# Attention and expert layer on one core: value products of two units in one group, probabilities in eight buffers

### What is the reference?

```python
xn = layernorm(x)
# attention: 8 heads of 16, low-rank projections q, k, v of xn
scores = jnp.einsum('bqhd,bkhd->bhqk', q, k) / DH ** 0.5
attn = jax.nn.softmax(scores, axis=-1)
att = jnp.einsum('bhqk,bkhd->bqhd', attn, v)
# feed-forward: h = layernorm(xn) * ln_w + ln_b
routed = sum over experts e: (silu(xe @ gate[e]) * (xe @ up[e])) @ down[e]
#        with xe = h * (sigmoid(max logit) where argmax == e, else 0)
shared = silu(h @ sh_gate) * (h @ sh_up) @ sh_down
out = x + ...            # with the attention and feed-forward branches, as above
```

### What was edited?

The exponentials of a unit go to one of four pairs of buffers instead of one of two; the added four buffers lie in XFT, which the loop doesn't use otherwise. The value products of units u and u+1 (u even) run together in gap 2 of unit u+1, as sixteen matmuls of 512 columns, and no value products run in gap 3 or in the even unit. The amount of arithmetic is the same.

```diff
-        PR = U1[:, 0:4096].rearrange("p (s j n) -> p s j n", s=4, j=2)
+        PRS = [T[:, 0:4096].rearrange("p (s j n) -> p s j n", s=4, j=2) for T in (U1, XFT)]
...
+        def probs(v, hp):
+
+            return PRS[v // 2 % 2][:, (v % 2) * 2 + hp]
...
-                if v >= 2:
-                    act.wait_ge(pv_done, v - 1)
-                nc.scalar.activation(PR[:, (v % 2) * 2 + hp], PS[:, 2 * hp:2 * hp + 2, :], ACT.Exp,
+                if v >= 4:
+                    act.wait_ge(pv_done, v - 3)
+                nc.scalar.activation(probs(v, hp), PS[:, 2 * hp:2 * hp + 2, :], ACT.Exp,
                                      scale=SCALE).then_inc(p_done, 1)
...
-            def values(b, u, part):
+            def values(b, u):
 
                 g, qh, kt = u // (2 * TB), u // TB % 2, u % TB
-                q = slice(part * (CH // 2), (part + 1) * (CH // 2))
-                if part == 0:
-                    if kt == 0 and b * 4 + u // TB:
-                        pe.wait_ge(o_ev, b * 4 + u // TB)
-                    if kt == 0 and qh == 0:
-                        pe.wait_ge(vst_done, b * G + (g + 1))
-                    pe.wait_ge(p_done, b * (2 * UPB) + (2 * u + 2))
-                for j in range(HG):
-                    last = mm(PS[j * VM:(j + 1) * VM, 6, q], VST[:, g, kt, j, :], PR[:, (u % 2) * 2 + j // 2, j % 2, q],
-                              start=(kt == 0 and part == 0), stop=(kt == TB - 1 and part == 1))
-                if part == 1:
-                    last.then_inc(pv_done, 1)
+                if kt == 0 and b * 4 + u // TB:
+                    pe.wait_ge(o_ev, b * 4 + u // TB)
+                if kt == 0 and qh == 0:
+                    pe.wait_ge(vst_done, b * G + (g + 1))
+                pe.wait_ge(p_done, b * (2 * UPB) + (2 * u + 4))
+                for v in (u, u + 1):
+                    for j in range(HG):
+                        last = mm(PS[j * VM:(j + 1) * VM, 6, :], VST[:, g, v % TB, j, :], probs(v, j // 2)[:, j % 2, :],
+                                  start=(v % TB == 0), stop=(v % TB == TB - 1))
+                last.then_inc(pv_done, 2)
...
-                        else:
-                            values(b, u, gap - 2)
+                        if gap == 2 and u % 2:
+                            values(b, u - 1)
```

### What does the profiler show before the change?

The page is one execution under the profiler, slowest core; times in us unless marked ns, Lnnn a source line. Parts: engine busy times, 40 slices in busy tenths (PEclk is TensorE's granted clock), DMA queues, the critical chain, the costliest instruction groups (busy, mean ns, idle before and its releaser), DMA issues.

```text
span 664.7 us, 10621 instructions
## 1 busy us (share of the span) xinstructions
PE 586.4 (88%) x4002; PEld 254.6 (38%) x4002; DVE 495.3 (75%) x1009; ACT 373.1 (56%) x520; POOL 129.1 (19%) x127
## 2 busy tenths in 40 slices
PE   2736546788889999999999999999999999999996
PEld 1525332334443434443444344344433434333332
DVE  6969537799977787788878787878787878788240
ACT  1535520011226757666666666676666666766896
POOL 6657230774000000000000000000000000057630
PEclk9969666699999999999999999999999999999999
DMA  5969959921000000000165000003720000011130
GB/s 130 156 149 174 156 145 237 170 78 32 9 6 13 17 13 19 13 13 17 30 114 90 15 13 17 17 14 69 117 52 14 13 17 13 15 37 48 51 104 25
DMA packets 49221, 40.40 MB, mean 61 GB/s; under 512 B 6579, under 2 KB 41907, under 8 KB 49171
## 3 DMA queue, kind: packets, MB, share of 16 engines
q1 hardware_dynamic: 47123, 35.50, 27.8%
q0 software_dynamic: 2048, 4.23, 2.5%
HBM read 23.35 MB, written 16.07 MB: 59 GB/s over the span
## 4 chain that ended last, share of the span: by engine, by line
PE 71%; DVE 13%; DMA 5%; ACT 3%; issue 3%; POOL 2%; SPq 1%; ACTq 0%; DVEq 0%
PE PS L946 19%; PE PS L792 18%; PE PS L931 15%; DVE MXP L631 6%; PE PS L901 5%; DMA split_scr<-U 4%; PE PS L896 4%; PE PS L864 3%; PE PS L906 2%; ACT U L527 2%; PE PS L916 1%; DVE U L712 1%; DVE U L711 1%; POOL U L401 1%; DVE U L619 1%
## 5 line engine op out<-in xcount | busy, mean ns | idle before, releaser
L631 DVE TENSOR_REDUCE MXP<-PS 128x1 f32<-128x512 f32 x512 | 336.6, 688 | 94.6 <-PE PS L792 94.1
L527 ACT ACTIVATE U<-PS 128x1024 f32<-128x1024 f32 x256 | 252.2, 1022 | 88.8 <-PE PS L931 82.9
L792 PE MATMUL PS<-KS,QS 96*128 96x512 bf16 x512 | 197.0, 393 | 26.8 <-DVE MXP L631 19.9
L946 PE MATMUL PS<-U 128*32 128x256 f32 x2048 | 159.5, 390 | 0.4 <-ACT U L527 0.4
L931 PE MATMUL PS<-QS,KS 99*128 99x512 bf16 x512 | 151.1, 379 | 1.8 <-ACT U L527 0.9
L792 PEld LDWEIGHTS PS<-KS,QS 96*128 96x128 bf16 x512 | 49.7, 97 | 143.9 <-DVE MXP L631 90.2
L425 POOL COPY U<-VALL 128x544 f32 (+1 forms) x8 | 5.3, 665 | 414.4 <-PE PS L946 414.4
L946 PEld LDWEIGHTS PS<-U 128*32 128x32 f32 x2048 | 42.5, 108 | 79.0 <-issue 73.2
L931 PEld LDWEIGHTS PS<-QS,KS 99*128 99x128 bf16 x512 | 47.6, 98 | 61.1 <-issue 15.0
L549 ACT ACTIVATE U<-PS 128x512 f32<-128x512 f32 x16 | 9.6, 597 | 60.7 <-PE PS L864 60.7
L508 ACT ACTIVATE U<-PS 128x256 f32<-128x256 f32 x41 | 15.7, 383 | 48.7 <-PE PS L906 48.7
(11 more groups left out here) (110 smaller groups left out, 517.7 us busy)
## 6 DMA issues: line engine op xcount, KB each, us to landing
split_scr<-U SPq DMA_DIRECT2D x16, 384.0 KB, 5.8
QS<-split_scr SPq DMA_DIRECT2D x24, 256.0 KB, 7.1
KS<-split_scr SPq DMA_DIRECT2D x24, 256.0 KB, 7.8
slot_x<-ZER SPq DMA_DIRECT2D x1, 2795.0 KB, 23.5
U<-slot_x SPq DMA_DIRECT2D x43, 65.0 KB, 1.8
slot_y<-U SPq DMA_DIRECT2D x41, 64.0 KB, 1.5
RES<-in_x_dram SPq DMA_DIRECT2D x8, 256.0 KB, 2.9
out_dram<-RES SPq DMA_DIRECT2D x3, 512.0 KB, 5.1
```

The lines of the kernel that those rows point to most:

```text
L527: nc.scalar.activation(PR[:, (v % 2) * 2 + hp], PS[:, 2 * hp:2 * hp + 2, :], ACT.Exp, scale=SCALE).then_inc(p_done, 1)
L631: nc.vector.tensor_reduce(MXP[:, slot, row, j % 2:j % 2 + 1], PS[:, 4 + j % 2, :], AX.X, ALU.max).then_inc(a_max, 1)
L792: mm(PS[:, 4 + kh, :], QS[0:KR, par, head, qt * P:(qt + 1) * P], KS[0:KR, par, head, kh * CH:(kh + 1) * CH], start=True, stop=True).then_i ...
L946: last = mm(PS[j * VM:(j + 1) * VM, 6, q], VST[:, g, kt, j, :], PR[:, (u % 2) * 2 + j // 2, j % 2, q], start=(kt == 0 and part == 0), stop ...
```

### What were the times without the change?

| | before |
|---|---|
| median of 3 runs | 662.79 us (662.13 to 664.08) |
| the profiled execution | 666.43 us, its span 664.7 us |
| TensorE matmul busy | 586.4 us, 88% |
| VectorE busy | 495.3 us, 75% |
| ScalarE busy | 373.1 us, 56% |
| chain that ended last | PE 71%, DVE 13%, DMA 5%, ACT 3% |
| granted TensorE clock, 150 us to the end | 1.00 |

### What was predicted before the run?

TensorE and VectorE were taken to alternate as the loop's limit, with ScalarE limiting the last 20 units. 663 us before, plus 8 for batches with blocks and 8 for the end, gave 679 us, range 664 to 694.

### Faster or slower?

New time over old: 1.0452, so slower.

The changed kernel takes 692.56 us (median of 4 runs, 691.68 to 695.76) against 662.84 us before: 4.5% slower, ratio 1.0452 with a 95% interval of 1.0427 to 1.0476.

A forecast was written before the change was run, and what follows sets the result against it.

The forecast's parts named there:

- The direction: Whole kernel: slower by over 0.3%, chance 0.78; within 0.3% 0.06, faster by over 0.3% 0.16.
- the main cause: Loop: for the group's 1.85 us VectorE gets no new block, holds at most about 1.1 us of work, idles some 1.4.
- TensorE's saving: Value products: four halves in one group occupy about 1.85 us against 2.3 to 2.6, gaining 0.5 to 0.7 per pair.
- The blocks' term: Batches with blocks of maxima: 124 us against 122 each, some 8 us more for the 3.4 batches.
- The 8.35 us: Pair whose tile has "yx" right behind the group: longer VectorE idle time, about 8.35 us against 7.94.
- the pause of 1.4 us: VectorE at the group: next block reaches it 0.32 + 1.85 + 0.34 = 2.5 us after the last started; some 1.4 idle.
- The end: Last 20 units: two buffered exponentials no longer cover the group, about 0.85 us more per pair, 8 us in all.
- The way to be wrong that I named: Loop: VectorE's idle time already exists in another form, TensorE's 0.6 us comes through in half the pairs; 645 us.

### Why was the prediction right, and where it was too small?

**The direction, and the main cause: right.** The forecast was 679 us, in a range of 664 to 694, and slower, because the long group leaves the other engines without work; the kernel came out at 692.56 us, near the upper end of the range. The main cause is that the value products of two units now hold TensorE for 1.85 us at a stretch, while only two PSUM banks feed VectorE's row maxima. In a pair of units without a tile or an output VectorE idles 1.48 us at once, where the forecast had 1.4 and where before it paused four times for 0.20 us, and then the blocks wait for VectorE. Shown by the length of the group alone: with the same buffers and the same 512-column matmuls, but one group of 1.0 us for each unit, the kernel took 653.98 us, 38.6 us less than the changed kernel and 1.2% less than the one before. Shown by the reductions alone: cut to a quarter of their columns, the change turned a batch from 5.4 us longer into 2.3 us shorter. The eight buffers alone, with the old value products, took 661.51 us beside 662.59 before, so they aren't it.

Of the 30.7 us by which the loop grew in the profiled executions, 16.1 are the longer pairs of three batches, 4.8 went with a lower clock there, and 9.8 lie in the last batch, some 8 of them in its last 20 units, which have no blocks of maxima.

**TensorE's saving: the right kind, and the size depends on the pair.** The group's 1.85 us was foreseen exactly. The saving was put at 0.5 to 0.7 us for a pair of units; with short reductions it was 0.40 us (6.17 to 5.77) in pairs without a tile or an output, 0.83 us in pairs with an output alone, and none (7.94 to 8.02) in pairs whose expert tile starts right behind the group. The forecast hadn't seen what the value products covered: a tile runs its first matmul for the hidden layer ("gu", line 901 before), then goes through ScalarE and VectorE, and comes back to TensorE three gaps later ("ht", line 906). With no value products in those gaps TensorE gets there early and waits.

**The blocks' term: too small by more than half.** This is the step that failed in size: "8 x 8.35 + 5 x 7.45 + 3 x 6.6 = 124 us against 122" for a batch, 2 us more (over the 3.4 batches with blocks that is about 7 us, not the "some 8" that the forecast wrote down). Measured is 131.6 us against 126.2, 5.4 more, in the first batch, which ran at full clock. By kind of pair:

| pairs of a batch | change foreseen, us | change measured, us |
|---|---|---|
| eight with a tile right behind the group | +3.3 | +6.4 |
| five with a tile away from the group | -2.5 | -0.2 |
| three without a tile | +1.2 | -0.8 |

The eight went from 7.94 us to 8.67 (8.35 was foreseen), and the one in which a set of maxima ends from 8.73 to 10.01. The 8.35 us left VectorE some 2.3 us of idle time (8.35 less 8 x 0.65 for reductions and 0.85 for the tile); measured were 2.13 us over the group and the tile's first matmuls behind it, and another 0.64 us at the next long piece, "gu". Of the five, the two with nothing else in them went only to 7.67 us (7.45 was foreseen): the tile's work did fill part of the pause, but "gu" made VectorE wait again, and the two with an output became 0.27 us longer. Of the three without a tile, two hold an output and became 0.41 us shorter, which took back part of the other two errors; why they gained isn't shown. Three batches took 16.1 us more for all this, where the forecast's sum had about 6.

A part of it comes from a row read wrongly. The forecast took 0.34 us from the start of a block to the start of its reduction (382.38 to 382.72). But VectorE was at work on a tile until then, and the reduction at 382.72 is that of the block before, which started at 381.50:

```profile
382.32 0.48 DVE L726 SCALAR_TENSOR_TENSOR U<-U,PS 128x256 f32<-128x256 f32 x1
```

Where VectorE really waits for the block, its reduction starts 0.43 us after it (607.09 to 607.52). With that the pause of 1.4 us comes out at 1.5, as measured: some 0.1 us for each of a batch's 16 pairs.

**The clock: not in the sum.** TensorE was always at full speed in the loop before, and I left it so. In the profiled execution of the changed kernel two stretches ran at half speed behind waits for VectorE, and the batches with them were 3.3 and 1.5 us longer than the one without. That the waits brought the drops is likely but not shown: the same wait passed without a drop in the first batch.

**The end: right.** The last 20 units were put at 8 us more, because ScalarE's two sets of scores don't cover the group. With groups of one unit there alone the kernel took 685.22 us, 7.3 us less than the changed kernel; a pair took 5.03 us as foreseen (4.2 + 0.85).

**The other side.** The way to be wrong that I named, 645 us, needed VectorE's idle time to be there already in another form. It was there in part, 0.8 us in a pair without a tile in four pauses and 1.9 us in a pair with one in three. But the long group put more in their place: 1.48 us in the first kind of pair and 2.77 us (2.13 and 0.64) in the second.

### What carries over to other kernels?

Before grouping matmuls on one engine, compare the length of the group with the work that its consumers have in hand: buffered items times their time each (here VectorE had about 1.1 us of work, and its next reduction started 2.6 us after the last block before the group, 604.92 to 607.52). Of the three forms run here, groups of 1.0 us were the best, half groups of 0.57 us next, and groups of 1.85 us the worst. A pause of a consumer that has no slack isn't made good: the pair without a tile is VectorE's eight reductions, 5.0 us, plus its pause. Where a forecast is the difference of two sums of many pairs, an error of 0.3 us in a pair is the whole answer; walk one pair of each kind through gap by gap, including what the moved work used to hide and the pairs that hold an output. And read a latency only from a row in which the later engine was waiting.

### What did the runs show of the hardware?

The granted clock fell behind waits that are short. In a loop whose records show TensorE busy 82% to 99% of each 10 us, a wait of 1.20 us, with shorter ones near it, went before 6.67 us at a granted clock of 0.50; another stretch of 3.4 us at half speed came behind waits of at most 0.46 us. It wasn't there in every batch, although each makes the same waits: the first batch had none. Where it falls differs between executions: with groups of one unit in the last 20 units only, the three batches, whose program is the same, had one stretch of 3.4 us in the first and one in the second, and took 133.1, 133.1 and 131.6 us. With short reductions, or with groups of one unit throughout, the loop had no such stretch.

The time of a group goes with its columns, plus a small price for each entry: one half group of 256 columns for four heads took 0.57 us (585.34 to 585.91), two back to back 1.00 us, the 512 columns of one unit 1.0 us, and those of two units 1.85 us. By these rows an entry costs about 0.15 us, an estimate (2 x 0.57 less 1.00, or 2 x 1.0 less 1.85).
